# A new table of steps for a fused bidirectional Mamba and mixture-of-experts kernel

### What is the reference?

```python
# x: (8, 1024, 128); two layers, each followed by a layer norm
res = x
xn = layernorm(x) * gamma + beta
out = res + mamba(xn, f_...) + mamba(xn[:, ::-1], b_...)[:, ::-1]
# mamba: u, z = split(xn @ in_w.T); u = silu(conv4(u) + conv_b); x_dbl = u @ xproj_w.T
#        dt = softplus(x_dbl[:8] @ dt_w.T + dt_b)
#        for each n of 16 states: h = exp(dt*A_n)*h + dt*B_n*u ; y += h*C_n   (scan over time)
#        y = (y + u*D) * silu(z) ; return y @ out_w.T
x = layernorm(x + out)
# mixture of experts: top 2 of 8 experts of x @ Wg + bg, weights by softmax of the two logits
h = x @ W0[e] + b0[e];  g = silu(x @ W1[e] + b1[e]);  y_e = (h*g) @ W2[e] + b2[e]
x = layernorm(x + sum of the two experts' weighted y_e)
```

### What does the change do?

The table of a segment is made anew.

- The u projection of a segment moves from steps 0 and 1 of the segment before to steps 14 and 15 of the segment before that (`EARLY_U`); its evacuations wait for the last readers of `uc`'s two halves instead of for both drives.
- The one SiLU session for z and u in step 6 becomes two: u in step 2, z in step 12. The experts' units start at other steps, so that their SiLU falls into steps 2, 8 and 12 of a segment (before: 6, 11 and 1); adjacent SiLUs share one pair of table loads.
- The x projection moves from step 8 to 4, dt from 10 and 11 to 6 and 7, z from 3 and 4 to 9 and 11, softplus from 12 to 10, with what follows from them.
- Routing moves from steps 10 to 14 to steps 13 to 23, with VectorE's part cut into five pieces (17, 18, 20, 21, 23) where it was three; the scatters go from steps 16 to 30 to steps 22 to 32, the gathers from 41 to 56 to 43 to 53.
- At the start, the weights of the two directions are loaded under semaphores of their own, and the tap weights and decay rates are made later in the program.

```diff
@@ -47,18 +47,20 @@
 
 
 FINISH = {2: ("turn", 0), 3: ("turn", 1), 5: ("out", 0)}
-PREPARE = {0: ("u", 0), 1: ("u", 1), 3: ("z", 0), 4: ("z", 1), 8: ("xdbl", 0), 10: ("dt", 0), 11: ("dt", 1)}
-GATE, SESSION, ROWS_OUT, SOFT, SUM, SKIP, ODD = 1, 6, 10, 12, 13, 13, 14
-B_TURN, DTU_TURN = 9, 15
-NEXT_TURN = {29: 0, 30: 1, 45: 2, 46: 3}
-ROUTE = {12: ("best", 0), 13: ("comb", 0)}
-ROUTE_TILES = {10: [("x1T", 0), ("x1T", 1)], 11: [("logits", 0)], 13: [("rank", 0)]}
-WEIGH = {46: 0, 50: 1, 54: 2, 58: 3}
-MIX = {51: 0, 58: 1}
+PREPARE = {9: ("z", 0), 11: ("z", 1), 4: ("xdbl", 0), 6: ("dt", 0), 7: ("dt", 1)}
+GATE, U_SESSION, Z_SESSION, ROWS_OUT, SOFT, SUM, SKIP, ODD = 1, 2, 12, 6, 10, 11, 14, 12
+B_TURN, DTU_TURN = 5, 13
+EARLY_U = {14: 0, 15: 1}
+NEXT_TURN = {28: 0, 29: 1, 44: 2, 45: 3}
+ROUTE = {17: ("best", 0), 18: ("best", 1), 21: ("slots", 0), 23: ("comb", 0)}
+RATIO = 20
+ROUTE_TILES = {13: [("x1T", 0), ("x1T", 1)], 16: [("logits", 0)], 19: [("rank", 0)]}
+WEIGH = {48: 0, 52: 1, 54: 2, 58: 3}
+MIX = {53: 0, 59: 1}
 NORMS = {
-    6: [("stats", -1, 1)], 7: [("spread", -1, "mid")], 8: [("root", -1, "mid"), ("newton", -1, "mid")], 9: [("apply", -1, 1)],
-    59: [("stats", 2, 0), ("stats", -2, 2)], 60: [("spread", 0, "ends")], 61: [("root", 0, "ends")],
-    62: [("newton", 0, "ends")], 63: [("apply", -2, 2)], 2: [("apply", 1, 0)],
+    6: [("stats", -1, 1)], 7: [("spread", -1, "mid")], 8: [("root", -1, "mid"), ("newton", -1, "mid")], 10: [("apply", -1, 1)],
+    60: [("stats", 2, 0), ("stats", -2, 2)], 61: [("spread", 0, "ends")], 62: [("root", 0, "ends"), ("newton", 0, "ends")],
+    63: [("apply", -2, 2)], 2: [("apply", 1, 0)],
 }
 
 
@@ -71,11 +73,11 @@
     return table
 
 
-SCATTER = spread_out(16, 17, 18, 18, 20, 20, 22, 22, 24, 24, 26, 26, 28, 28, 30, 30)
-GATHER = spread_out(41, 42, 42, 44, 44, 46, 46, 48, 50, 50, 52, 52, 54, 54, 56, 56)
-SP_EVENTS = {1: ("store", -3), 12: ("res_load", 0), 52: ("xn_load", 2)}
-UNIT_STARTS = (36, 41, 47, 52, 57, 63, 68, 73, 79, 84, 89, 95)
-AROUND = (32,) + UNIT_STARTS + (100,)
+SCATTER = spread_out(22, 22, 23, 24, 24, 25, 26, 26, 27, 28, 28, 29, 30, 30, 31, 32)
+GATHER = spread_out(43, 44, 44, 45, 46, 46, 47, 48, 48, 49, 50, 50, 51, 52, 52, 53)
+SP_EVENTS = {1: ("store", -3), 13: ("res_load", 0), 52: ("xn_load", 2)}
+UNIT_STARTS = (38, 42, 48, 54, 58, 64, 70, 74, 80, 86, 90, 96)
+AROUND = (34,) + UNIT_STARTS + (102,)
 
 
 def start_of(u):
@@ -105,6 +107,7 @@
             ffn_at(start_of(u) + 3 + j, "h", 2 * u + j, 0)
 
 SCRATCH_TILES = ("u", "z", "xdbl", "dt", "turn", "out", "xnT", "x1T", "logits", "rank", "fold", "g", "h", "bT", "dT", "drv", "mix")
+SILUS = ("silu", "zsilu", "ucsilu")
 BY_VECTOR = ("out", "rank", "h", "mix")
 
 
@@ -130,6 +133,8 @@
     if local in PREPARE:
         name, i = PREPARE[local]
         tiles.append((name, (seg + 1) // NSEG, (seg + 1) % NSEG, i))
+    if local in EARLY_U:
+        tiles.append(("u", (seg + 2) // NSEG, (seg + 2) % NSEG, EARLY_U[local]))
     if local == B_TURN:
         tiles.append(("bT", *following_of(seg), 0))
     if local == DTU_TURN:
@@ -157,18 +162,20 @@
     takes = [("take", off, t, back) for t, off, back in left if t[0] in BY_VECTOR]
     decays = [("decay0", *at(k + 2))] + evacs
     if (k + 1) % N in PLAIN:
-        decays.insert(0 if local == SESSION + 1 else len(decays), ("decay1", *at(k + 1)))
+        decays.append(("decay1", *at(k + 1)))
     events = [("row_load", *at(k + 3))]
     if local == N - 1:
         events.append(("uc0", *following))
-    if ROUTE.get(k - 1, ("",))[0] == "best":
-        decays.insert(1, ("ratio", -1))
+    if k == RATIO:
+        decays.append(("ratio", -1))
     decays[1:1] = [e for e in NORMS.get(k, []) if e[0] == "root"]
     if (k + 2) % N in TURNED:
         decays[1:1] = [("decay1", *at(k + 2)), ("turned_drive", *at(k + 2))]
     events += decays
     events += ffn_slot(k, "silu")
-    if local == SESSION:
+    if local == U_SESSION:
+        events.append(("ucsilu", *following))
+    if local == Z_SESSION:
         events.append(("zsilu", *following))
     if local == SOFT:
         events.append(("soft", *following))
@@ -238,6 +245,7 @@
         elif e[0] == "spread":
             NORM_NO[b, e[2]] = len(NORM_NO)
 TILE_AT = {(e[0], b + e[1], e[2]): n for (b, e), n in TILE_NO.items() if e[0] in ("fold", "g", "h")}
+TILE_AT.update({("u", b + e[1], *e[2:]): n for (b, e), n in TILE_NO.items() if e[0] == "u"})
 TILE_AT.update({("mix", b + e[1], e[3]): n for (b, e), n in TILE_NO.items() if e[0] == "mix"})
 
 
@@ -432,6 +440,7 @@
 
 
         mamba_loaded, ffn_loaded = sem("mamba_loaded"), sem("ffn_loaded")
+        way_loaded = [sem(f"way_loaded_{i}") for i in range(2)]
         x_loaded, res_loaded, rows_ready, stored = (sem(n) for n in ("x_loaded", "res_loaded", "rows_ready", "stored"))
         a_ready, one_ready, pad_ready = sem("a_ready"), sem("one_ready"), sem("pad_ready")
         stats_ready, var_ready, log_ready, root_ready = sem("stats_ready"), sem("var_ready"), sem("log_ready"), sem("root_ready")
@@ -495,11 +504,12 @@
             return state[:, i].rearrange("p h t -> p (h t)").rearrange("p (e t) -> p e t", t=TAPS)
 
         mamba_loads = [
-            (ident[:], a["ident"]), (flip[:], a["flip"]), (prio[:], a["prio"]),
+            (ident[:], a["ident"]), (flip[:], a["flip"]),
             (gamma[:], a["gamma"].rearrange("(p o) -> p o", o=1)), (beta[:], a["beta"].rearrange("(p o) -> p o", o=1)),
         ]
+        way_loads = []
         for i, d in enumerate(DIRS):
-            mamba_loads += [
+            way_loads += [[
                 (in_z[:, i, :], a[d + "in_w"][:, DI:2 * DI]),
                 (state[:, 2 + i, 0, 0:DI], a[d + "in_w"][:, 0:DI]),
                 (taps(i), a[d + "conv_w"].rearrange("(o e) t -> o e t", o=1).to_broadcast([P, DI, TAPS])),
@@ -511,9 +521,9 @@
                 (out_w[:, i], a[d + "out_w"].rearrange("(h p) d -> p h d", p=P)),
                 (xproj[:, i, :, BC:XR], a[d + "xproj_w"][:, 0:R].rearrange("(h p) r -> p h r", p=P)),
                 (xproj[:, i, :, 0:BC], a[d + "xproj_w"][:, R:R + BC].rearrange("(h p) r -> p h r", p=P)),
-            ]
+            ]]
         ffn_loads = [
-            (wg[:], a["Wg"]), (bg[:], a["bg"].rearrange("(o e) -> o e", o=1).to_broadcast([P, E])),
+            (prio[:], a["prio"]), (wg[:], a["Wg"]), (bg[:], a["bg"].rearrange("(o e) -> o e", o=1).to_broadcast([P, E])),
         ]
         raw_loads = [
             (b1[:], a["b1"].rearrange("p e j -> p (e j)")), (b0[:], a["b0"].rearrange("p e j -> p (e j)")),
@@ -546,6 +556,9 @@
             sp.dma_start(xn[:], x_rows[0]).then_inc(x_loaded, 16)
             for dst, src in mamba_loads:
                 sp.dma_start(dst, src).then_inc(mamba_loaded, 16)
+            for i in range(2):
+                for dst, src in way_loads[i]:
+                    sp.dma_start(dst, src).then_inc(way_loaded[i], 16)
             sp.dma_start(res[:], x_rows[0]).then_inc(res_loaded, 16)
             for dst, src in ffn_loads:
                 sp.dma_start(dst, src).then_inc(ffn_loaded, 16)
@@ -679,6 +692,9 @@
                         mm = pe.transpose(bank[:, j * P:(j + 1) * P], xn[:, (BLK - 1 - r) if d else r, :],
                                           (flip if d else ident)[:])
                 elif name == "u":
+                    if q == 0 and c == 0 and i == 0:
+                        pe.wait_ge(way_loaded[d], 16 * len(way_loads[d]))
+                        pe.wait_ge(taps_ready, d + 1)
                     claim()
                     for t in range(TAPS):
                         mm = pe.matmul(bank, in_u[:, d, t, i * P:(i + 1) * P],
@@ -811,7 +827,6 @@
                         scratch_tile(b, off, name, *arg)
 
             pe.wait_ge(mamba_loaded, 16 * len(mamba_loads))
-            pe.wait_ge(taps_ready, 2)
             pe.wait_ge(pad_ready, 1)
             iterations(iteration)
 
@@ -903,8 +918,11 @@
                 for i in range(2):
                     left_wait(act, b, ("z", off, s, i))
                 act.activation(gate[:, s % 2], gate[:, s % 2], ACT.Silu)
+
+            def u_silu(b, off, s):
+
                 for i in range(2):
-                    left_wait(act, b, ("u", off, s, i))
+                    bank_wait(act, TILE_AT["u", b + off, s, i])
                 act.activation(uc[:], uc[:], ACT.Silu).then_inc(uc_ready, 1)
 
             def even_u(q, s):
@@ -930,19 +948,29 @@
                 act.wait_ge(exp_ready, q * NSEG + s + 1)
                 act.activation(dt[:, s % 2], dt[:, s % 2], ACT.Ln, bias=1.0).then_inc(soft_ready, 1)
 
+            def rates():
+
+                for i in range(2):
+                    act.wait_ge(way_loaded[i], 16 * len(way_loads[i]))
+                act.activation(a_exp[:], a_log[:], ACT.Exp).then_inc(a_ready, 1)
+                act.wait_ge(a_ready, 1)
+                act.activation(a_neg[:], a_exp[:], ACT.Copy, scale=-1.0).then_inc(a_ready, 1)
+                act.wait_ge(a_ready, 2)
+
```

(42 more changed lines are left out.)

### Where does the old version spend its time?

One profiled execution on the slowest core, in us unless ns is written; L12 is line 12 of the kernel. 1 busy time (PEld: TensorE's weight loads), 2 busy tenths in 40 slices (PEclk: granted clock), 3 DMA queues, 4 the chain that ended last, 5 costly groups with the idle time before them and its releaser, 6 DMA issues. The chain is left out here.

```text
span 2616.3 us, 41617 instructions
## 1 busy us (share of the span) xinstructions
PE 2155.8 (82%) x12906; PEld 1596.8 (61%) x12906; DVE 1882.6 (72%) x2557; ACT 1946.2 (74%) x3638; POOL 1971.9 (75%) x1394
## 2 busy tenths in 40 slices
PE   3777667988889888889888888888888898788994
PEld 1555545666666666567666566666665666667763
DVE  2999987778777787787877787777777778775211
ACT  4888766887787878888778878778778877776342
POOL 2999889777978778886878768787788868795312
PEclk8889787998999989989899889999889988999897
DMA  4444435656566656566556655665566665665662
GB/s 144 154 156 167 133 131 198 199 190 187 186 208 204 186 190 193 183 209 190 183 188 205 186 186 176 211 205 180 188 202 192 198 189 176 200 199 175 199 199 70
DMA packets 325644, 478.42 MB, mean 183 GB/s; under 512 B 32024, under 2 KB 207408, under 8 KB 325424
## 3 DMA queue, kind: packets, MB, share of 16 engines
q1 hardware_dynamic: 317232, 458.97, 55.2%
q0 software_dynamic: 8192, 16.79, 2.0%
HBM read 445.82 MB, written 29.83 MB: 182 GB/s over the span
## 5 line engine op out<-in xcount | busy, mean ns | idle before, releaser
L1085 POOL TENSOR_TENSOR state<-state,rows_bc 128x1024 f32<-128x1024 f32 x512 | 1204.6, 2359 | 171.2 <-DVE last L1265 148.8
L654 PE MATMUL y_acc<-ident,state 128*128 128x128 f32 x4096 | 589.9, 291 | 187.5 <-POOL state L1085 187.4
L654 PEld LDWEIGHTS y_acc<-ident,state 128*128 128x128 f32 x4096 | 499.8, 151 | 240.0 <-POOL state L1085 219.0
L1257 DVE TENSOR_TENSOR_SCAN state<-decay,last,drive 128x512 f32<-128x512 f32 x400 | 501.0, 1274 | 103.1 <-ACT decay L841 39.9
L1257 DVE TENSOR_TENSOR_SCAN state<-decay,drive 128x512 f32<-128x512 f32 x400 | 477.3, 1215 | 72.1 <-ACT decay L841 55.8
L1074 POOL TENSOR_TENSOR drive<-dtu,rows_bc 128x512 f32<-128x512 f32 x288 | 367.6, 1277 | 95.5 <-DMA rows_bc<-bc_rows 92.6
L793 PE MATMUL scratch<-xsT,w 128*128 128x128 f32 x2704 | 413.4, 299 | 0.0
L793 PEld LDWEIGHTS scratch<-xsT,w 128*128 128x128 f32 x2704 | 347.0, 201 | 92.7 <-issue 92.7
L829 ACT ACTIVATE decay<-dt,a_neg 128x512 f32<-128x512 f32 x512 | 361.9, 713 | 18.0 <-POOL dt L1092 17.4
L1234 DVE TENSOR_TENSOR drive<-dtu,rows_bc 128x512 f32<-128x512 f32 x512 | 349.2, 682 | 4.4 <-DMA rows_bc<-bc_rows 1.4
L1279 DVE TENSOR_TENSOR hg<-scratch,g_act 128x512 f32<-128x512 f32 x184 | 125.6, 683 | 242.0 <-PE scratch L793 226.3
(11 more groups left out here) (153 smaller groups left out, 2992.7 us busy)
## 6 DMA issues: line engine op xcount, KB each, us to landing
rows_bc<-bc_rows SPq DMA_DIRECT2D x512, 512.0 KB, 4.3
w<-in_W SPq DMA_DIRECT2D x522, 256.0 KB
xs<-x_sorted SPq DMA_DIRECT2D x184, 64.0 KB, 3.9
y_sorted<-ys SPq DMA_DIRECT2D x88, 128.0 KB, 3.7
rows_bc<-in_W SPq DMA_DIRECT2D x30, 256.0 KB
xn<-in_x SPq DMA_DIRECT2D x8, 512.0 KB, 6.8
res<-in_x SPq DMA_DIRECT2D x8, 512.0 KB, 6.3
out<-x SPq DMA_DIRECT2D x8, 512.0 KB, 5.2
```

The lines of the kernel that those rows point to most:

```text
L654: mm = pe.matmul(y_acc[:, i, h * P:(h + 1) * P], state[:, k % 4, h, i * P:(i + 1) * P], ident[:], start=False, stop=(n == N - 1), is_trans ...
L1085: pool.tensor_tensor(state[:, k % 4], state[:, k % 4], rows_bc[:, row(q, k), 1:2, :].to_broadcast([P, NH, CH]), ALU.mult).then_inc(product ...
L1257: dve.tensor_tensor_scan(state[:, k % 4, h, :], decay, drive, last[:, n, h:h + 1] if s % NC else 0.0, ALU.mult, ALU.add).then_inc(scan_rea ...
```

### How fast was the old version?

| | before |
|---|---|
| median of 3 runs | 2616.8 us (2616.17 to 2617.35) |
| the profiled execution's own time / span | 2617.99 us / 2616.3 us |
| TensorE busy | 2155.8 us, 82% |
| VectorE busy | 1882.6 us, 72% |
| ScalarE busy | 1946.2 us, 74% |
| GpSimd busy | 1971.9 us, 75% |
| mean granted TensorE clock | 0.899 of full |
| mean DMA rate | 183 GB/s |

### What was predicted before the run?

No single engine was taken to bound the steady part; time is lost where one has too much in one step and holds up others. The terms: 2616.8 - 30 - 24 - 4 + 20 = 2579 us, range 2545 to 2614 us.

### Did it help?

Run time went up by 3.0%.

| | before | after |
|---|---|---|
| median | 2616.5 us (2612.01 to 2617.35, 4 runs) | 2695.5 us (2686.96 to 2699.61, 4 runs) |
| ratio, 95% interval | | 1.0301 [1.0272, 1.0330] |
| profiled execution, its time / span | 2617.99 / 2616.3 us | 2697.78 / 2696.0 us |
| mean granted TensorE clock | 0.899 | 0.889 |

The account below looks back on a forecast made before the run.

Parts of the forecast that it names:

- term for new collisions: Some 20 us lost: new collisions, u projections on TensorE at the segment's seam, second table-load pairs in segments without experts.
- term for the SiLU sessions: ScalarE's sessions moved to even steps should take away about a third of VectorE's second-decay waits: 30 us gained.
- term for the routing: VectorE's small operations, spread over steps 17 to 23, should cost 3 us less per sequence: 24 us gained.
- The rival that was named: U projections in steps 14 and 15 delay the seam 2 us in 32 segments, routing gives nothing: about 2640 us; slower 0.15.
- The start: At the kernel's start, forward weights no longer wait for the backward ones: perhaps 4 us gained.

### Why was the prediction wrong?

The prediction said 2579 us (2545 to 2614), faster with a chance of 0.77. The kernel took 2695.5 us, 3.0% slower.

**The main cause, which the prediction did not have.** The new step numbers put the last store of a sequence's expert rows on SyncE behind two weight loads, of which the first waits for a product of its own step, while GpSimd needs the rows one step later. This is worth about 68 of the 79 us, by the runs told below. The two step tables give it:

| event of a sequence | before | after |
|---|---|---|
| h product of the new sequence's first tile | step 39 | step 41 |
| load of the fifth tile, which waits for that product | step 40 | step 41 |
| h product of the second tile | step 40 | step 42 |
| load of the sixth tile, which waits for that product | step 41 | step 42, ahead of the store |
| last store of the old sequence's expert rows | step 40, behind the fifth tile's load | step 42 |
| first gather of the stored rows | step 41 | step 43 |

It comes from the distance of the first two units: they started at steps 36 and 41, now at 38 and 42. With five steps between them each load came a step after its product, and the sixth tile's load a step after the store; with four, each load stands in the step of its product, and both stand ahead of the store. SyncE goes through its events in order. Before, it waited 0.3 to 1.1 us at the fifth tile's load and issued the store within 0.03 us of the rows being ready. Now it waited 6.6 to 11.2 us at that load in each of the six sequences, sent the transfers of both loads, and issued the store 8.6 to 9.7 us after the rows were ready. The store then also took longer to land, 3.6 to 6.0 us from its issue in place of 1.7 to 2.2 us. In the sequence looked at the rows were ready at 1407.9 us and the store went out at 1416.8 us; GpSimd stood 12.1 us at the gather, and its drive and product, needed by VectorE and TensorE, stood behind it.

With the stores ahead of the loads the changed kernel took 2627.6 us in place of 2695.5; with only the gathers three steps later it took 2646.5 us; and the kernel before, with that one store a step later and nothing else, took 2686.9 us in place of 2619.0, its own time beside it. So by the medians the late store is worth about 68 us both as a thing taken away and as a thing added, of the 79 us. That the two agree so well is in part luck: the first moves all stores of a sequence and not the last alone, the second sets the store a little later against the gather than the change does, and by the ratio it is 60 us, with an interval of 42 to 78 us. Some 10 us of loss remain for all the rest of the new table: 11 us by the difference, 8 us by the ratio of the changed kernel with its stores ahead of the loads, 1.0031 [1.0009, 1.0052].

**The step of the prediction that failed** is its term for new collisions, "some 20 us back", a sum for all that might go wrong that gave no place to the queue of transfers. None of the terms went through the order of SyncE's events, though the new starts of the units, the store and the gathers all stand in the diff. The collision measured about 68 us by itself. The trace of the kernel before showed that there was no slack: GpSimd already stood 6.2 to 6.6 us at the first gather, until the rows had landed, though the profile names a scan that ended a little later. There the wait held up little, as VectorE stood still for an h product meanwhile and came to its next scan 2 us after GpSimd's drive was ready:

```profile
1369.66 1.28 POOL L1074 TENSOR_TENSOR drive<-dtu,rows_bc 128x512 f32<-128x512 f32 x1
...
1371.56 0.69 DVE L1279 TENSOR_TENSOR hg<-scratch,g_act 128x512 f32<-128x512 f32 x1 [3.36 <-PE scratch L793]
...
1372.95 2.33 DVE L1257 TENSOR_TENSOR_SCAN state<-decay,drive 128x512 f32<-128x512 f32 x2
```

**The term for the SiLU sessions, 30 us of gain, has no support.** It held that sessions in even steps would spare the odd ones, where ScalarE has three decays and four turned drives. The trace shows the reverse: a session in step 2, 8 or 12 fills the even step, so that ScalarE starts the odd step behind it late, and the second decay for the step after that, made last in the odd step, comes too late. VectorE waited for the second decay 201.7 us, 95.7 before, and 167 of the 201.7 us stand in steps 4, 10 and 14 of a segment, two behind the sessions. There are also 193 table loads where there were 177 (each 1.28 us), the extra pairs in the segments that have no experts yet. What the longer wait costs in time is not shown: with the decay put ahead of the evacuations it fell to 136.5 us, but ScalarE then waited 126.0 us for the decay's buffer (8.7 us in the change) and the kernel took 2721.1 us, 26 us more. No run put the sessions back alone.

**The term for the routing, 24 us of gain, was right in one half and measured about zero.** It held that two lumps of small operations on VectorE stall the other engines, and that these operations cost less when they are spread. Steps 12 and 13 of a sequence fell from 12.5 and 7.1 us to 5.4 and 3.3, as forecast. But the prediction took for granted that the small operations keep their durations, and wrote that GpSimd has no scatters in steps 17 to 23, while the new table has scatters from step 22 on. Spread over full steps, some of the operations run beside GpSimd's products and last until those end; all routing operations of VectorE together took 117.1 us in place of 74.2. From the changed kernel's timeline, VectorE and GpSimd:

```profile
1297.89 2.03 DVE L1386 SCALAR_TENSOR_TENSOR work<-first,logits 128x64 f32<-128x64 f32 x1
...
1307.55 2.35 DVE L1351 TENSOR_TENSOR_SCAN ends<-ones_f,ntiles 128x8 f32<-128x8 f32 x1
```

```profile
1297.47 2.37 POOL L1110 TENSOR_TENSOR state<-state,rows_bc 128x1024 f32<-128x1024 f32 x1 [3.43 <-DVE state L1291]
...
1307.51 2.35 POOL L1110 TENSOR_TENSOR state<-state,rows_bc 128x1024 f32<-128x1024 f32 x1
```

Both end with the product that had begun before them. Before, the same two took 0.22 and 0.17 us, each in all eight sequences, in steps in which GpSimd stood idle for some 5 us. With the routing alone put back (its scatters left where they are), the changed kernel took 2697.0 us, and what steps 16 to 31 won (10.0 us) steps 0 to 15 lost (9.9 us). That the stretched operations are what ate the gain is likely from these rows, but no run shows it by itself.

**The rival that was named came true in one half.** It had the u projections in steps 14 and 15, at the seam of two segments, cost 2 us in each of 32 segments, and the routing give nothing. The routing gave nothing. Steps 14 and 15 did grow (in the first segment from 6.3 and 3.9 us to 8.7 and 7.4 us), but with only the projections put back the kernel took 2731.0 us: in the new table they are worth 35 us, and not a cost. In the first segment steps 1 and 3 shrank by 7.4 us together and steps 4 and 5 grew by 6.3 us; which of this is the projections' is not told apart.

**The start**, a term of 4 us, had the right sign: the first scan began at 51.6 us, 59.8 before, 8 us sooner. It did not reach the end: the first sequence's scans took 230.6 us, 222.8 before.

What stays open is how the remaining 10 us divide, how much of the stall's cost is TensorE's lower clock behind it, and why the early projections, worth 35 us beside the same table without them, leave no gain against the kernel before. The runs show that the steps of a segment trade with each other (what one loses another takes), but no run split that further.

### What carries over to other kernels?

When events are renumbered in a static table, write down for each in-order queue, that of the transfers too, which entry waits for what and which entry stands behind it; the dangerous one is a cheap transfer that is needed soon and stands behind one that waits for this step's work. Where the trace names a releaser, look at when the other things waited for were done: a second one that was ready only just before has no slack either. A lump of small operations that fills another engine's idle time need not get cheaper by being spread over that engine's busy time. And a large entry in a list of waits says where an engine stood, not what the time hangs on: an order that took a third of one away made another wait and cost 26 us here.

### What did the hardware show that was not expected?

Small operations of VectorE with two inputs in SBUF that started beside GpSimd's `TENSOR_TENSOR` on SBUF were held until it ended. The one on 128x64 elements had a median of 0.225 us before and 2.023 us after, the scan on 128x8 elements 0.174 and 2.359 us, and the maximum of the latter (2.370 us) is about the duration of one of GpSimd's products (2.36 us). One operation with a single input in SBUF did so too, the `TENSOR_SCALAR` on 128x8 elements, with 0.16 us at best and a median of 2.27 us before and 3.04 us after. In the sequence looked at it began beside the issue of a scatter and ended only with the product that followed:

```profile
1325.10 3.04 DVE L1394 TENSOR_SCALAR wsum<-ratio 128x8 f32<-128x8 f32 x1
```

```profile
1324.71 1.01 POOL L1178 DMA_INDIRECT x_sorted<-x,slots  x1 [0.17 <-DVE state L1291]
1325.73 2.37 POOL L1110 TENSOR_TENSOR state<-state,rows_bc 128x1024 f32<-128x1024 f32 x1
```

The reductions of 128x64 elements, with one input in SBUF, took 0.21 to 0.22 us each in both kernels. VectorE's large operations of this kernel, which take one input from PSUM, kept their durations beside the same products (the drives 0.68 us before and after, the scans without a start value 1.22 us).

The Trainium skill, SBUF — State Buffer, section "SBUF: two separate sides", says that VectorE and GpSimd share a pair of SBUF ports as an exclusive lock for a whole instruction, and that a VectorE operation with two SBUF inputs takes it against a GpSimd operation that reads SBUF. The trace agrees in the two held operations shown with the routing, 2.03 and 2.35 us beside products of 2.37 and 2.35 us.
